# DLRM tower with recursive cross layers on one core: part of the seventh pair's layer 2 after the last layer 1, one product chunk moved from GpSimd to VectorE, h1's bias as a weight row, last z2 summed on TensorE

**Trace summary.** The page is one execution under the profiler, slowest core; times in us unless marked ns, Lnnn a source line. Parts: engine busy times, 40 slices in busy tenths (PEclk is TensorE's granted clock), DMA queues, the critical chain, the costliest instruction groups (busy, mean ns, idle before and its releaser), DMA issues.

```text
span 372.9 us, 4122 instructions
## 1 busy us (share of the span) xinstructions
PE 306.3 (82%) x1622; PEld 140.5 (38%) x1622; DVE 278.0 (75%) x136; ACT 91.1 (24%) x179; POOL 253.0 (68%) x248
## 2 busy tenths in 40 slices
PE   0029759599998969999989798999899989975981
PEld 0029322143333335534343254443333644422360
DVE  1000599599999987998699949997999999919210
ACT  1001021530144014412350027120801461113020
POOL 4757747898859887988789877977792078106700
PEclk9999989889999999999999989999999999996997
DMA  6407987939954991399129982994099914000000
GB/s 230 101 7 257 416 333 211 415 159 365 419 221 126 410 416 57 124 420 417 48 78 331 199 357 68 380 420 184 5 358 226 398 44 193 2 0 0 0 2 0
DMA packets 21555, 78.25 MB, mean 210 GB/s; under 512 B 10688, under 2 KB 15552, under 8 KB 17312
## 3 DMA queue, kind: packets, MB, share of 16 engines
q1 hardware_dynamic: 10464, 75.35, 54.0%
q0 software_dynamic: 4096, 1.06, 2.2%
q10 hardware_dynamic: 6976, 1.58, 2.1%
HBM read 76.39 MB, written 1.57 MB: 209 GB/s over the span
## 4 chain that ended last, share of the span: by engine, by line
PE 46%; POOL 27%; issue 7%; DVE 7%; DMA 6%; ACT 3%; SPq 1%; ACTq 0%; DVEq 0%; POOLq 0%
PE acc L550 41%; POOL gath L263 14%; POOL x0sh_own L293 9%; DVE x0sh_shared L508 4%; DMA x0sh_own<-x_scratch 4%; POOL relu_z L271 3%; PE aux L647 2%; PE aux L639 2%; ACT x_ps L331 2%; DMA x_scratch<-x_t 1%; DVE ring L486 1%; DVE ring L500 1%; ACT x_sb L331 1%; POOL z L271 1%; PE aux L571 1%
## 5 line engine op out<-in xcount | busy, mean ns | idle before, releaser
L550 PE MATMUL acc<-ring,w_sb 128*64 128x512 f32 x640 | 148.7, 615 | 11.6 <-DVE ring L486 7.2
L263 POOL DMA_INDIRECT gath<-table,rows_sb x128 | 121.8, 952 | 42.9 <-issue 34.6
L293 POOL TENSOR_TENSOR x0sh_own<-x0sh_own,x_sb 128x1024 f32<-128x1024 f32 x40 | 93.5, 2375 | 37.5 <-ACT x_sb L331 37.5
L500 DVE TENSOR_TENSOR ring<-x0sh_own,x_ps 128x2048 f32<-128x2048 f32 x48 | 106.1, 2278 | 0.0
L550 PEld LDWEIGHTS acc<-ring,w_sb 128*64 128x64 f32 x640 | 56.9, 141 | 92.1 <-issue 75.4
L550 PE MATMUL acc<-x0sh_own,w_sb 128*64 128x512 f32 x384 | 85.3, 594 | 0.0
L486 DVE TENSOR_TENSOR ring<-x0sh_own,aux 128x2048 f32<-128x2048 f32 x16 | 35.9, 2281 | 37.2 <-DMA x0sh_own<-x_scratch 31.1
L511 DVE TENSOR_TENSOR x0sh_own<-x0sh_own,x_ps 128x2048 f32<-128x2048 f32 (+1 forms) x32 | 62.4, 2011 | 0.0
L331 ACT ACTIVATE x_ps<-acc 64x512 f32<-64x512 f32 x62 | 35.3, 570 | 81.5 <-PE acc L550 68.5
L508 DVE TENSOR_TENSOR x0sh_shared<-x0sh_shared,x_ps 128x2048 f32<-128x2048 f32 x16 | 35.9, 2283 | 20.7 <-ACT x_ps L331 20.7
L550 PEld LDWEIGHTS acc<-x0sh_own,w_sb 128*64 128x64 f32 x384 | 28.9, 137 | 50.0 <-issue 46.9
(11 more groups left out here) (34 smaller groups left out, 87.9 us busy)
## 6 DMA issues: line engine op xcount, KB each, us to landing
x0sh_own<-x_scratch SPq DMA_DIRECT2D x23, 2048.0 KB, 14.6
x0sh_shared<-x_scratch SPq DMA_DIRECT2D x8, 2048.0 KB, 7.7
x0rep<-x_scratch SPq DMA_DIRECT2D x8, 512.0 KB, 7.7
gath<-table,rows_sb POOLq DMA_INDIRECT x128
x0sh_own<-x_scratch SPq DMA_DIRECT2D x2, 1024.0 KB, 9.2
w_sb<-w SPq DMA_DIRECT2D x2, 512.0 KB, 5.7
x_scratch<-x_t ACTq DMA_DIRECT2D x8, 128.0 KB, 2.0
x0far<-x_scratch SPq DMA_DIRECT2D x8, 128.0 KB, 8.4
```

The source lines that it names most:

```text
L263: pool.indirect_dma_start(out=gath[p % 2][:, D * jj:D * jj + D], out_offset=None, in_=table, in_offset=bass.IndirectOffsetOnAxis(ap=rows_s ...
L293: nc.gpsimd.tensor_tensor(chunk, chunk, x2_sb[:], ALU.mult).then_inc(p2_pool, 1)
L500: nc.vector.tensor_tensor(ring[:, turn % RING, :, :], x0_chunks(q, GC * g, GC), x1_bc, ALU.mult).then_inc(ring_ready, 1)
L550: last = nc.tensor.matmul(to[64 * t:64 * t + 64, :], w, prod[:, TILE * t:TILE * t + TILE], start=start, stop=stop)
```

**Starting point.**

| | us |
|---|---|
| median of 3 runs | 375.59 (373.86 to 375.75) |
| the profiled execution's own time | 374.65 |
| span of its profile | 372.9 |
| TensorE matmul busy | 306.3 (82%) |
| VectorE busy | 278.0 (75%) |
| GpSimd busy | 253.0 (68%) |
| ScalarE busy | 91.1 (24%) |

**Task.**

```python
e = stack([tbl_f[ids[:, f]] for f in range(32)], axis=1)      # 512 x 32 x 16
x0 = xk = e
for W in (W0, W1, W2):                                         # 32 x hk_1 x 64
    xk = relu(einsum('bmd,bhd,mhk->bkd', x0, xk, W))
    outs.append(sum(xk, axis=2))                               # z0, z1, z2: 512 x 64
h = concatenate([z0, z1, z2, dense_ctx], axis=1)               # 512 x 208
h = maximum(h @ W_top1 + b_top1, 0)                            # 512 x 512
h = maximum(h @ W_top2 + b_top2, 0)                            # 512 x 256
y = h @ W_top3
```

**Change tried.**

- Layer 2 of the seventh pair (p = 6) runs only its first five groups where it stood. The other three (chunks 6 to 11) run behind layer 1 of the eighth pair. VectorE forms chunks 6, 7 and 10 of them after that layer's products, from x2 in SBUF. The PSUM banks of these units are assigned anew, and layer 2 of the last pair sums in what held x1.
- In the last pair VectorE forms the four chunks 12 to 15 as 12, 13 and 14 with 15, each over both column tiles, instead of as two column halves of all four.
- GpSimd forms four layer-2 chunks (2, 3, 8, 9) instead of five in the six pairs in which it gathers; VectorE forms chunk 11 there with chunk 10.
- b_top1 is a row of the weights against a row of ones, so that one activation of 512 columns makes h1 instead of four of 128.
- In the tail the z2 sum of the last pair is made by eight accumulated matmuls with the folding matrix instead of three additions on VectorE and one matmul; the half of h1 that needs z0 and z1 comes before z2 is there; dummy matmuls stand in other places. VectorE instead of GpSimd sums z2 of the seventh and z1 of the eighth pair.

```diff
@@ -23,10 +23,7 @@
 NL = NC // LC
 RING = 5
 L2_ORDER = [*range(NG - LC // GC, NG), *range(NG - LC // GC)]
-P2_POOL = (2, 3, 8, 9, 11)
-P2_DVE = ((0, 2), (4, 2), (6, 2), (10, 1))
-P2_TURN = {c: n + 3 for n, (first, count) in enumerate(P2_DVE) for c in range(first, first + count)}
-P2_DVE_OPS = 2 + len(P2_DVE)
+DEFERRED = 5
 N0 = 4
...
@@ -149,12 +146,50 @@
         y_ready = sem("y_ready")
         y_out = sem("y_out")
 
+        def z2_ps(i):
+
+            return aux[0:K, TILE:TILE + P] if i == NB - 1 else aux[0:K, P:2 * P]
+
+        def h1_ps(i):
+
+            return x2_ps[:, 0:TILE] if i == NB - 1 else aux[:, 0:TILE]
+
...
 
+        def pool_chunks(p):
+
+            return (2, 3, 8, 9, 11) if p >= NP - 2 else (2, 3, 8, 9)
+
+        def dve_chunks(p):
+
+            if p == NP - 1:
+                return ((12, 1), (13, 1), (14, 2), (0, 2), (4, 2), (6, 2), (10, 1))
+            return ((0, 2), (4, 2), (6, 2), (10, 1 if p == NP - 2 else 2))
+
+        def late_dve_chunks(p):
+
+            return dve_chunks(p)[2:] if p == NP - 2 else ()
+
+        def dve_steps(p):
+
+            return len(dve_chunks(p)) + (0 if p == NP - 1 else 2)
+
+        def p2_dve_until(p, c):
+
+            done = sum(dve_steps(n) for n in range(p))
+            if c >= NC - LC and p < NP - 1:
+                return done + 2
+            late = [n for n, (first, count) in enumerate(dve_chunks(p)) if first <= c < first + count]
+            return done + dve_steps(p) - len(dve_chunks(p)) + late[0] + 1
+
+        def p2_pool_until(p, c):
+
+            return sum(len(pool_chunks(n)) for n in range(p)) + pool_chunks(p).index(c) + 1
+
         PER_PAIR = NG + G0
 
...
@@ -169,12 +204,16 @@
 
             if p == 0 and layer == 0:
                 return 0
+            if p >= NP - 2 and layer:
+                return {(NP - 2, 1): 3 * NP - 5, (NP - 1, 1): 3 * NP - 3, (NP - 2, 2): 3 * NP - 2, (NP - 1, 2): 3 * NP - 1}[p, layer]
+            return 3 * p + (-1, 1, 3)[layer]
+
+        def bank(p, layer):
+
             if p == NP - 1 and layer == 2:
-                return 3 * p + 2
-            return 3 * p + (-1, 1, 3)[layer]
-
-        def bank(p, layer):
-
+                return x1_ps[:, 0:TILE]
+            if p >= NP - 2 and layer:
+                return acc[layer - 1] if p == NP - 2 and layer == 2 else acc[(NP - 1 - p) % 2]
             return acc[unit(p, layer) % 2]
 
...
@@ -288,7 +328,7 @@
 
             def layer2(p):
                 pool.wait_ge(x2_sb_ready, p + 1)
-                for c in P2_POOL:
+                for c in pool_chunks(p):
                     chunk = x0_chunks(p % 2, c, 1)[:, 0, :]
                     nc.gpsimd.tensor_tensor(chunk, chunk, x2_sb[:], ALU.mult).then_inc(p2_pool, 1)
 
...
@@ -356,11 +398,12 @@
             def layer1_done(p):
                 act.wait_ge(ring_used, layer1_turn(p, NG - 1) + 1)
                 if p:
-                    act.wait_ge(p2_dve, P2_DVE_OPS * p)
+                    act.wait_ge(p2_dve, sum(dve_steps(n) for n in range(p)) - len(late_dve_chunks(p - 1)))
                 for t in range(2):
                     spread_tile(bank(p, 1), x2_ps, t).then_inc(x2_ready, 1)
                 if p:
-                    act.wait_ge(p2_pool, len(P2_POOL) * p)
+                    act.wait_ge(p2_pool, sum(len(pool_chunks(n)) for n in range(p)))
+                    act.wait_ge(p2_dve, sum(dve_steps(n) for n in range(p)))
                 spread(bank(p, 1), x2_sb, x2_sb_ready)
                 if p:
                     act.wait_ge(z_added[1], p)
@@ -400,15 +443,13 @@
             def copy_z2(i):
 
                 act.wait_ge(z_folded, 2 * i + 2)
-                nc.scalar.activation(mlp_in_2d[0:K, i, :], aux[0:K, P:2 * P], ACT.Copy).then_inc(mlp_in_ready, 1)
+                nc.scalar.activation(mlp_in_2d[0:K, i, :], z2_ps(i), ACT.Copy).then_inc(mlp_in_ready, 1)
 
             def finish_h1(i):
                 act.wait_ge(h1_mm, i + 1)
                 if i:
                     act.wait_ge(h2_mm, i)
-                for c in range(C1):
-                    nc.scalar.activation(h1[:, c, :], aux[:, P * c:P * c + P], ACT.Relu,
-                                         bias=bt1_sb[:, c:c + 1]).then_inc(h1_ready, 1)
+                nc.scalar.activation(h1[:], h1_ps(i).rearrange("p (c n) -> p c n", n=P), ACT.Relu).then_inc(h1_ready, 1)
 
...
@@ -453,6 +494,10 @@
                     copy_x0(p + 2)
                 if q == 0 and i:
                     finish_h1(i - 1)
+                if p == NP - 2:
+                    continue
+                if p == NP - 1:
+                    layer2_done(p - 1)
                 if q == 1 and i:
                     finish_y(i - 1)
                 layer2_done(p)
@@ -503,13 +548,36 @@
             def layer2(p):
                 for t in range(2):
                     dve.wait_ge(x2_ready, 2 * p + t + 1)
+                    if p == NP - 1:
+                        continue
                     half = x0sh_shared[:, :, TILE * t:TILE * t + TILE]
                     x2_half = x2_ps[:, TILE * t:TILE * t + TILE].unsqueeze(1).broadcast_to([P, LC, TILE])
                     nc.vector.tensor_tensor(half, half, x2_half, ALU.mult).then_inc(p2_dve, 1)
-                for c, n in P2_DVE:
+                for c, n in dve_chunks(p):
+                    if (c, n) in late_dve_chunks(p):
+                        continue
                     chunk = x0_chunks(p % 2, c, n)
                     nc.vector.tensor_tensor(chunk, chunk, x2_bc[n - 1], ALU.mult).then_inc(p2_dve, 1)
 
+            def layer2_late(p):
+                dve.wait_ge(x2_sb_ready, p + 1)
+                for c, n in late_dve_chunks(p):
+                    chunk = x0_chunks(p % 2, c, n)
+                    nc.vector.tensor_tensor(chunk, chunk, x2_sb[:].unsqueeze(1).broadcast_to([P, n, PAIR]),
+                                            ALU.mult).then_inc(p2_dve, 1)
+
+            def sum_z(p, l, no):
+                r = relu_z[l]
+                dve.wait_ge(acc_read, unit(p, l) + 1)
+                nc.vector.tensor_tensor(r[:, 0:256], r[:, 0:256], r[:, 256:512], ALU.add).then_inc(z_last, 1)
+                dve.wait_ge(z_last, 2 * no + 1)
+                nc.vector.tensor_tensor(r[:, 0:128], r[:, 0:128], r[:, 128:256], ALU.add).then_inc(z_last, 1)
+                dve.wait_ge(z_last, 2 * no + 2)
+                q = p % 2
+                nc.vector.tensor_tensor(z[l][p // 2 % 2][:, BS * q:BS * q + BS], r[:, 0:BS], r[:, BS:P],
+                                        ALU.add).then_inc(z_added[l], 1)
+
+            nc.vector.memset(mlp_in_2d[K:K + ND + 1, :, :], 1.0).then_inc(ones_set, 1)
             dve.wait_ge(ids_in, 16)
             dve.wait_ge(base_in, 16)
             nc.vector.tensor_tensor(rows_sb[:], ids_sb[:], base_sb[:].unsqueeze(1).broadcast_to([P, NP, FJ]),
@@ -531,15 +599,11 @@
                 layer1(p)
                 if p + 1 < NP:
                     layer0(p + 1)
+                else:
+                    layer2_late(p - 1)
                 layer2(p)
-
-            r = relu_z[2]
-            dve.wait_ge(acc_read, unit(NP - 1, 2) + 1)
-            nc.vector.tensor_tensor(r[:, 0:256], r[:, 0:256], r[:, 256:512], ALU.add).then_inc(z_last, 1)
-            dve.wait_ge(z_last, 1)
-            nc.vector.tensor_tensor(r[:, 0:128], r[:, 0:128], r[:, 128:256], ALU.add).then_inc(z_last, 1)
-            dve.wait_ge(z_last, 2)
-            nc.vector.tensor_tensor(z[2][(NB - 1) % 2][:, BS:P], r[:, 0:BS], r[:, BS:P], ALU.add).then_inc(z_added[2], 1)
+            sum_z(NP - 2, 2, 0)
+            sum_z(NP - 1, 1, 1)
 
 
         @block.tensor
@@ -575,8 +639,12 @@
 
             def begin_unit(p, layer):
 
-                if unit(p, layer) >= 2:
-                    pe.wait_ge(acc_read, unit(p, layer) - 1)
+                if p == NP - 1 and layer == 2:
+                    pe.wait_ge(ring_ready, layer1_turn(p, NG - 1) + 1)
+                elif p == NP - 1 and layer == 1:
+                    pe.wait_ge(acc_read, unit(p, 0) + 1)
+                elif unit(p, layer) >= 2:
+                    pe.wait_ge(acc_read, unit(p, 1) + 1 if layer == 2 else unit(p, layer) - 1)
 
...
@@ -609,10 +677,10 @@
             def layer2_group(p, n):
                 g = L2_ORDER[n]
                 for c in range(GC):
-                    if GC * g + c in P2_POOL:
-                        pe.wait_ge(p2_pool, len(P2_POOL) * p + P2_POOL.index(GC * g + c) + 1)
+                    if GC * g + c in pool_chunks(p):
+                        pe.wait_ge(p2_pool, p2_pool_until(p, GC * g + c))
                     else:
-                        pe.wait_ge(p2_dve, P2_DVE_OPS * p + P2_TURN.get(GC * g + c, 2))
+                        pe.wait_ge(p2_dve, p2_dve_until(p, GC * g + c))
                     done = both(bank(p, 2), w2_sb[:, GC * g + c, :], x0_chunks(p % 2, GC * g + c, 1)[:, 0, :],
                                 n == 0 and c == 0, n == NG - 1 and c == GC - 1)
                 if (n + 1) * GC % LC == 0:
...
```

(73 more changed lines are left out.)

**Predicted.** It took TensorE, starved at the last transition and waiting for GpSimd's z2 sum in two pairs, to set the time: 8.1 + 4.4 + 0.3 = 12.8 us, lowered to 11.6, so 364.0 us; range 361.0 to 368.5.

**After the run.** Faster: a run takes 2.9% less time than it did.

The changed kernel takes 363.29 us (median of 4 runs, 361.75 to 365.41) against 374.73 us before: ratio 0.9708, 95% interval 0.9667 to 0.975; by the medians 11.4 us less. The profiled execution has a span of 360.9 us instead of 372.9.

What follows compares the result with a forecast made beforehand.

Steps and rivals of the forecast that it cites:

- The last transition: Layer 1 to layer 2 of the last pair: 6.0 us idle plus 2.4 us clock less 0.3 us waits, 8.1 us saved.
- 2.4 us of low clock: First 16 records of the last layer 2: 5.89 us instead of 3.5, taken for a lower granted clock.
- 0.3 us of short waits: Last transition after the change: only short waits left, some 0.3 us for chunks 0 and 1.
- The single chunks: Last pair: products 12 and 13 come singly, the first about 3.5 us after the last layer 1, before deferred groups end.
- The pairs in which GpSimd gathers: Gathering pairs: 2.9 + 2.2 us of z2 waits and 1.8 us clock, less VectorE's 0.9, 0.4 and 1.2: 4.4 us net.
- the late z2 sum: Two gathering pairs: TensorE waits 2.87 and 2.19 us for GpSimd's z2; one chunk fewer (2.4 us) covers nearly all.
- The failed step: Gathering pairs: GpSimd's late z2 sum taken as what TensorE waits for, 2.87 and 2.19 us in two pairs.
- What VectorE pays for the moved chunk: Gathering pairs: pair 1 0.9 us longer, pair 6 0.4 us, some 0.6 us of gain left in each of two freed pairs.
- The feared case: VectorE paces every gathering pair (six times 1.1 us longer), late products return half of 8.1 us: 378.1 us; slower 0.03.
- The tail: After the last layer 2: h1 as one activation, eight short matmuls replacing three VectorE additions; 0.3 us gained.
- the three terms: Whole kernel: last transition 8.1 us, gathering pairs 4.4 us and tail 0.3 us, summing to 12.8 us.
- The reserve of 1.2 us: Whole kernel: sum of 12.8 us lowered to 11.6 us, as new small waits and the clock usually take part.

**Why the prediction was right, and where a step of it was not.**

The prediction was 364.0 us (361.0 to 368.5), 11.6 us less than before, faster with a chance of 0.94; measured were 363.29 us, 11.4 us less than before by the medians.

**The main cause of the gain** is the deferral: three layer-2 groups of the seventh pair, 24 matmul records in 5.3 us, run while ScalarE and VectorE prepare the last layer 2, where TensorE idled 6.00 us. From VectorE's first layer-2 product of the seventh pair to TensorE's last layer-2 record it took 59.46 us before and takes 52.06 now, 7.4 us less. With the deferral alone undone the kernel took 367.45 us, 0.982 of before (0.977 to 0.987) instead of 0.971, and that stretch 57.2 us.

**The last transition, from layer 1 to layer 2 of the last pair: 8.1 us predicted, 7.4 measured.** The prediction added 6.0 us of idle and 2.4 us of low clock, and took off 0.3 us of short waits. The mechanism was right, two sizes were a little off. The waits that stayed are 0.35 and 0.26 us, 0.6 together. The clock's part is 1.9 us here (TensorE's busy time from the start of that layer 2 to its end fell from 16.89 to 15.03 us). With 18 dummy matmuls in the gap of the kernel before, and nothing else changed, it was 2.2 us: the first 16 records fell from 5.89 to 3.65 us and the kernel took 372.2 us, 0.9929 of before (0.9895 to 0.9964). The prediction had put these records at 3.5 us. It inferred the clock from the length of the records; the granted clock shows it, 0.53 of full speed in the 4.9 us behind the gap and 1.00 with the dummies in it. The Trainium skill, "TensorE: Matmul & The Clock Gate", Part 1, says that the array's clock is gated by how busy it has been, and that the throttled state is the default which activity releases; by that, filling the gap with matmuls of any kind spares the clock, and these two runs agree.

**The single chunks** of the last pair (VectorE forms its first two products one chunk at a time) were counted in the prediction as a part of that gain: the first product is then there 3.5 us behind layer 1, before the deferred groups end. They bring nothing beside the deferral: with the two column halves of before in their place the same stretch took 52.06 us too, with one wait of 0.84 us instead of two of 0.35 and 0.26. Without the deferral they are worth 2.2 us (57.2 against 59.46). Two cures of one wait do not add up.

**The pairs in which GpSimd gathers: 4.4 us predicted, 5.1 measured, by a cause of which half was missed.** The prediction took the late z2 sum as what TensorE waits for (2.87 us in the third pair and 2.19 in the fifth) and let one GpSimd chunk less cover it. The sizes fit: the third pair got 2.36 us shorter, the fifth 3.94, of which 1.7 us are the clock's (1.8 predicted), the loss that followed the wait (47 records in 12.16 us, now in 10.48). With GpSimd's chunk given back both waits returned (2.69 and 2.14 us) and the kernel took 367.22 us, 0.984 of before (0.978 to 0.990). Which of the two pairs loses the clock is not set by the code: in the kernel with the dummy matmuls, whose code for these pairs is that of the kernel before, it was the third (47 records in 12.16 us behind a wait of 2.78 us) and not the fifth. One of the two had it each time.

But that z2 is late is not what costs. With z2 summed three gathers earlier in the kernel before, and all else the same, both waits were gone and the kernel took 374.72 us, 1.002 of before (0.9985 to 1.0059): TensorE waited 3.79 and 3.23 us for the far product instead, a product of x0 for layer 0 of the next pair which GpSimd makes behind all its gathers. GpSimd's total is some 37 us a pair (16 gathers of 1.25 us, five chunks of 2.35, three z sums of 1.6, and the far product). From VectorE's first layer-2 product of the first pair to that of the sixth it took 37.5 us a pair before, 37.1 in the trace with z2 moved, and 36.2 in one where chunk 11's product was left out altogether. So the other engines can go faster than GpSimd's 37 us, its total was the pace, and here only less work on GpSimd helped. The failed step is the reading of the first wait in a row as the limit; the next one stood right behind it, and showed 0.88 us already in the trace before.

**What VectorE pays for the moved chunk: 2.5 us predicted (0.9, 0.4 and 1.2), 1.3 to 1.4 measured.** With the product of that chunk left out altogether, six pairs together took 1.4 us less than in the changed kernel, and the kernel took 360.04 us. That is 3.4 us less by the ratios, but a kernel that kept the product, with column halves in the last pair and timed on the same chip, took 360.96 us, 0.9 us more, so that most of the 3.4 need not be the chunk's. The second pair, which was to get 0.9 us longer, got 0.7 longer, as VectorE had next to no idle there; the seventh got 0.06 longer, not 0.4; and the two freed pairs would be only 0.14 and 0.12 us shorter without VectorE's chunk, not 0.6 each. In these two VectorE (35.2 us) and the other engines limit almost alike. The feared case, VectorE as the pace of every pair with 378.1 us, needed the longest pairs to be VectorE's; they are TensorE's, 38.3 us with 3.0 us of idle on VectorE.

**The tail: 0.3 us predicted, 0.29 measured** in the trace (9.03 to 8.74 us from the last layer-2 record to the last activation). No run took its parts apart.

**Where luck helped.** The last transition came out 0.7 us below its term and the gathering pairs 0.7 above, so that the three terms sum to the predicted 12.8 us. The reserve of 1.2 us, taken off for small waits and the clock, was met by something else: 0.9 us more behind the last activation (7.47 to 8.33 us), a piece that lay anywhere between 7.2 and 8.3 us in the eight profiles. So it is 12.0 us in the spans and 11.4 in the timed runs. That the kernel with column halves was timed at 360.96 us, 0.965 of before, while its edited stretch is as long as that of the changed kernel, is not explained; the changed kernel was not timed again beside it.

**What to carry to other kernels.**

When an engine waits for a loaded neighbour, sum the neighbour's whole work for the period before moving the late item forward: if the sum is the period, only taking work away shortens it, and the cheapest place is an engine that idles in the longer periods. A gap at a serial handover is filled best with work of the same engine kept back for it (7.4 us here); dummy matmuls get back only the part of the loss that is clock (2.2 us). Two measures against one gap are worth little more than one.

**What the runs showed of the hardware.**

An addition on VectorE with both inputs in SBUF can be held up by GpSimd. The first of the new additions for z in the last pair (128x256) took 2.28 us where the same operation 3 us later took 0.42. VectorE's and GpSimd's timeline of the changed kernel:

```profile
338.01 2.28 DVE L572 TENSOR_TENSOR relu_z<-relu_z 128x256 f32<-128x256 f32 x1
...
340.79 0.42 DVE L572 TENSOR_TENSOR relu_z<-relu_z 128x256 f32<-128x256 f32 x1
```

```profile
328.31 11.70 POOL L333 TENSOR_TENSOR x0sh_own<-x0sh_own,x_sb 128x1024 f32<-128x1024 f32 x5 [18.01 <-ACT x_sb L373]
```

It ended at 340.29 us, 0.28 behind GpSimd's last chunk (340.01); with the deferral undone 0.27 behind it (344.86 and 344.59). With the column halves of before VectorE came there while GpSimd was in its fourth chunk of five, and two additions were held, each to the end of the chunk then running (GpSimd started its fifth at 335.51 us and ended it at 338.05):

```profile
334.60 1.23 DVE L568 TENSOR_TENSOR relu_z<-relu_z 128x256 f32<-128x256 f32 x1
335.86 2.34 DVE L570 TENSOR_TENSOR relu_z<-relu_z 128x128 f32<-128x128 f32 x1
```

They ended at 335.83 and 338.20 us. So the hold lasts to the end of one GpSimd instruction, and the next addition can be caught by the next one. The Trainium skill, "GPSIMD Engine Reference", section 1 (Specifications), lists GpSimd's SBUF interfaces as shared with VectorE, with contention for VectorE instructions that have two SBUF inputs; the traces agree, and VectorE's products beside GpSimd's chunks, with one input in PSUM, kept their 1.1 us a chunk. It cost nothing here, as the z sums had time to spare; three late products from SBUF (3.44 us) ran while GpSimd was idle.

The start is not the same from profile to profile: VectorE's first layer-2 product of the first pair began between 72.5 and 77.6 us in the eight profiles, and that difference is larger than several of the effects sought. The times from that product of one pair to that of the next repeated to 0.1 us in most pairs (35.15 to 35.18 us in eleven of the twelve that VectorE sets in the changed kernel, with column halves and with the deferral undone), so that they settle what the whole time cannot. One pair did not: the sixth took 38.2 us in five of the eight profiles, and 38.7 in the changed kernel and one other. What made the difference was not found.
